# Padded keys for one step of the scores, and an earlier end of one projection group, in a fused attention and channel-mix layer

**Trace summary.** The page is one execution under the profiler, slowest core; times in us unless marked ns, Lnnn a source line. Parts: engine busy times, 40 slices in busy tenths (PEclk is TensorE's granted clock), DMA queues, the critical chain, the costliest instruction groups (busy, mean ns, idle before and its releaser), DMA issues.

```text
span 623.5 us, 14370 instructions; the slowest of 8 cores (620.9 to 623.5 us)
## 1 busy us (share of the span) xinstructions
PE 581.7 (93%) x4657; PEld 261.4 (42%) x4744; DVE 335.0 (54%) x645; ACT 406.0 (65%) x486; POOL 144.0 (23%) x227
## 2 busy tenths in 40 slices
PE   0699999999999999999899999999999999999996
PEld 0244444444444444444344444444444444444442
DVE  2467355445454534536354455678985944656106
ACT  2697678788778788777887984477047446451360
POOL 4000521211220311212213111262420802605200
PEclk9999999999999999999999999999999999999999
DMA  8964852141331421433524415961894501501103
GB/s 178 223 192 152 119 79 69 29 84 27 64 58 27 71 51 28 76 48 58 93 53 77 81 40 162 175 158 40 125 151 75 175 29 19 184 2 68 68 0 136
DMA packets 61559, 55.25 MB, mean 89 GB/s; under 512 B 39472, under 2 KB 49712, under 8 KB 61488
## 3 DMA queue, kind: packets, MB, share of 16 engines
q1 hardware_dynamic: 51840, 38.57, 23.1%
q0 software_dynamic: 9216, 14.68, 17.6%
q10 hardware_dynamic: 432, 1.08, 0.6%
HBM read 44.08 MB, written 8.39 MB: 84 GB/s over the span
## 4 chain that ended last, share of the span: by engine, by line
PE 83%; DMA 5%; DVE 4%; issue 4%; ACT 2%; SPq 1%; DVEq 0%; POOL 0%; ACTq 0%; POOLq 0%
PE psP L298 15%; PE psO L359 14%; PE psS L352 13%; PE psS L462 7%; PE psS L478 6%; PE psP L322 6%; PE psO L470 4%; PE psS L470 4%; PE psP L306 4%; DMA ax<-x 4%; PE psO L462 2%; PE psO L478 2%; PE psS L306 2%; PE psS L322 2%; ACT er L564 2%
## 5 line engine op out<-in xcount | busy, mean ns | idle before, releaser
L564 ACT ACTIVATE er<-psS 128x1024 bf16<-128x1024 f32 (+1 forms) x288 | 275.3, 977 | 79.9 <-PE psS L352 54.7
L352 PE MATMUL psS<-qt,kt 64*128 64x512 bf16 (+3 forms) x640 | 109.1, 353 | 6.1 <-ACT er L564 2.0
L873 POOL TENSOR_SCALAR_AFFINE_SELECT em<-er 128x256 bf16<-128x256 bf16 x128 | 53.9, 438 | 260.6 <-ACT er L564 236.7
L359 PE MATMUL psO<-vsb,er 128*128 128x65 bf16 x1920 | 107.0, 194 | 2.7 <-DVE aoi L691 2.7
L359 PEld LDWEIGHTS psO<-vsb,er 128*128 128x128 bf16 x1920 | 77.3, 97 | 50.2 <-issue 46.7
L632 DVE CAST qraw<-psP 128x512 bf16<-128x512 f32 x64 | 44.1, 689 | 72.5 <-PE psP L298 72.4
L352 PEld LDWEIGHTS psS<-qt,kt 64*128 64x128 bf16 x640 | 28.8, 93 | 105.4 <-issue 103.3
L298 PE MATMUL psP<-h1t,wq 128*128 128x512 bf16 x235 | 67.7, 379 | 0.6
L298 PE MATMUL psP<-h1t,wk 128*128 128x512 bf16 x232 | 65.7, 380 | 1.0
L900 POOL TENSOR_TENSOR ax<-ax,vtmp 128x512 f32<-128x512 f32 x24 | 40.2, 1706 | 82.2 <-DVE vtmp L828 82.2
L584 ACT ACTIVATE rsb<-psS 128x512 bf16<-128x512 f32 x24 | 14.3, 596 | 59.6 <-PE psS L462 53.0
(11 more groups left out here) (83 smaller groups left out, 661.3 us busy)
## 6 DMA issues: line engine op xcount, KB each, us to landing
ax<-x SPq DMA_DIRECT2D x16, 512.0 KB, 8.0
swp<-qraw SPq DMA_DIRECT2D x256, 32.0 KB, 1.9
out<-ax SPq DMA_DIRECT2D x16, 512.0 KB, 2.8
xri<-x SPq DMA_DIRECT2D x9, 512.0 KB, 5.3
wvsb<-wv POOLq DMA_DIRECT2D x16, 128.0 KB, 7.6
wk<-wk POOLq DMA_DIRECT2D x8, 256.0 KB, 5.4
wq<-wq POOLq DMA_DIRECT2D x8, 256.0 KB, 5.3
wosb<-wo POOLq DMA_DIRECT2D x8, 256.0 KB, 4.8
```

What stands on the lines that cost most here:

```text
L352: ins = t.matmul(psS[n % 2][:, 512 * h + c0:512 * h + c0 + 512 - r0], kt[p % 2][64 * h:64 * h + 64, 128 * J:128 * J + 128], qt[p % 2][64 * ...
L359: return t.matmul(psO[:, 512 * h + 65 * b:512 * h + 65 * b + 65], weights, vsb[:, 1040 * J + 130 * p + 64 * h:1040 * J + 130 * p + 64 * h ...
L564: a.activation(er[n % 4][:, :].rearrange("p (a b) -> p a b", a=2)[:, :, 0:w], psS[n % 2][:, :].rearrange("p (a b) -> p a b", a=2)[:, :, 0: ...
L873: g.affine_select(em[d][:, :].rearrange("p (a b) -> p a b", a=2), er[n % 4][:, :].rearrange("p (a b) -> p a b", a=2)[:, :, c0:c0 + 128], [ ...
```

**Timings so far.**

| what | before |
|---|---|
| time, median of 3 | 623.97 us (623.81 to 625.8) |
| the profiled execution's own time | 625.05 us |
| its span on the slowest core | 623.5 us (cores 620.9 to 623.5) |
| granted TensorE clock, by core | 0.998 to 1.0 |
| TensorE matmul (PE) busy | 581.7 us, 93% |
| TensorE weight load (PEld) busy | 261.4 us, 42% |
| ScalarE (ACT) busy | 406.0 us, 65% |
| VectorE (DVE) busy | 335.0 us, 54% |
| Pool busy | 144.0 us, 23% |
| chain of waits that ended last | PE 83%, DMA 5%, DVE 4%, issue 4%, ACT 2% |

**Computes.**

```python
def attn(x, Wq, Wk, Wv, Wo, bo):            # x is the layernormed input
    q, k, v = split_heads(x @ Wq), split_heads(x @ Wk), split_heads(x @ Wv)
    q, k = apply_rope(q), apply_rope(k)
    sim = jnp.einsum('bid,bjd->bij', q, k) * 64 ** -0.5
    sim = jnp.where(causal, sim, -jnp.inf)
    out = jnp.einsum('bij,bjd->bid', softmax(sim), v)
    return merge_heads(out) @ Wo + bo

def ffn(x, W_r, W_k, W_v, mu_r, mu_k):      # x is layernormed again
    xr, xk = mu_r * x + (1 - mu_r) * x_prev, mu_k * x + (1 - mu_k) * x_prev
    return sigmoid(xr @ W_r.T) * (jnp.square(relu(xk @ W_k.T)) @ W_v.T)

x = x + attn(layernorm(x), ...)
x = x + ffn(layernorm(x), ...)
```

**Change tried.** The scores of step k=2 of each unit no longer read the keys of a head from 64 partitions. Pool copies the 128 keys of that step into `kz`, one 128-column block per head, with the other head's 64 partitions left at zero (cleared once at the start); two such pairs of blocks alternate by unit. Each head's scores are then one matmul over 128 partitions of keys and queries. Pool copies for unit u+1 behind the masks of unit u, and waits for its own masks first; TensorE waits for both copies. In pairs 5 and 6, of whose `MATMULS` the second bracket belongs to steps 3 to 9, the eight matmuls of the last query group (`("qk", p, 7)`) are placed at steps 3 and 4 in place of steps 3, 5, 7 and 9.

```diff
-        MATMULS.append([4, 2, 2] + [5, 0, 1, 0, 1, 0, 1] + [4, 1, 1, 2, 0, 2, 2, 2, 2, 2, 2]
+        MATMULS.append([4, 2, 2] + [6, 2, 0, 0, 0, 0, 0] + [4, 1, 1, 2, 0, 2, 2, 2, 2, 2, 2]
...
+    kz = sb("kz", [128, 512], BF16, 21504)
...
-                for J, c0, r0 in blocks(ic, k):
+                if k == 2:
+                    u = TCH * p + ic
+                    t.wait_ge(s_kz, 2 * (u + 1))
+                    for h in range(2):
+                        ins = t.matmul(psS[n % 2][:, 512 * h:512 * h + 256],
+                                       kz[:, 256 * (u % 2) + 128 * h:256 * (u % 2) + 128 * h + 128],
+                                       qt[p % 2][:, 512 * ic + 256:512 * ic + 512], start=True, stop=True)
+                for J, c0, r0 in blocks(ic, k) if k != 2 else ():
...
             g.memset(bass.AP(vsb, 64, [[16640, 128], [130, 128], [1, 1]]), 1.0).then_inc(s_ones, 1)
+            g.memset(kz[:, :], 0.0).then_inc(s_ones, 1)
+
+            def pad_keys(u):
+
+                p, ic = UNITS[u]
+                g.wait_ge(s_rope, 8 * p + 2 * ic + 1)
+                if u >= 2:
+                    g.wait_ge(s_sc, U_FIRST[u - 2] + 3)
+                for h in range(2):
+                    g.tensor_copy(kz[64 * h:64 * h + 64, 256 * (u % 2) + 128 * h:256 * (u % 2) + 128 * h + 128],
+                                  kt[p % 2][64 * h:64 * h + 64, 512 * ic + 256:512 * ic + 384]).then_inc(s_kz, 1)
+                    g.wait_ge(s_kz, 2 * u + h + 1)
+
             g.wait_ge(s_h1, TT - 1)
+            g.wait_ge(s_ones, 2)
+            pad_keys(0)
             load_values(1)
...
+                if u + 1 < len(UNITS):
+                    g.wait_ge(s_msk, 4 * u + 4)
+                    pad_keys(u + 1)
                 if ic in (1, 2) and p < NP - 2:
                     g.wait_ge(s_pmm, SLOT["qk", p, 7] + 1)
```

More of the change, by code:

```diff
@@ L253, in _build_nc @@
         s_ones, s_msk, s_bias, s_add = sem("s_ones"), sem("s_msk"), sem("s_bias"), sem("s_add")
+        s_kz = sem("s_kz")
         s_tr, s_vmm, s_pmm, s_sc, s_pv, s_od = (sem("s_tr"), sem("s_vmm"), sem("s_pmm"), sem("s_sc"),
```

**Effect.** The edit hardly moved the run time (-0.28%).

| what | before | after |
|---|---|---|
| time, median of 20 runs each | 624.09 us (623.4 to 625.8) | 621.85 us (621.26 to 626.01) |
| ratio of after to before, 95% interval | | 0.9972 (0.9963 to 0.998) |
| the profiled execution's own time | 625.05 us | 626.01 us |
| its spans | 620.9 to 623.5 us | seven cores 618.0 to 619.4 us, core 2 624.0 us |

The kernel is faster by 2.2 us at the median.

What follows compares the result with a forecast made beforehand. TensorE was taken to set the pace in attention, busy 93% of the span, paying for switches between whole and half array. Sum: 623.97 - 2.9 + 0.6 - 1.0 = 620.7 us, range 618.6 to 622.6.

Steps and rivals of the forecast that it cites:

- A gain of over 0.3%: Whole kernel: faster by over 0.3%, chance 0.73; within 0.3% 0.20, slower by over 0.3% 0.07.
- 0.09 us for each unit: k=2 scores on the whole array: 0.22 us in place of 0.31 us, 2.9 us over 32 units.
- the way in: TensorE going from the whole array to half its rows before the 256-column k=2 scores: about 0.1 us.
- the way out: TensorE going back from half its rows to the whole array after the k=2 scores: 0.11 us.
- units in which a wait swallows the gain: Attention units where a wait for VectorE's division or ScalarE takes up the saving: 0.6 us taken off.
- Pool's copies: Two small new copies between masks and scores, 1.8 us available in a pair's second unit; counted as nothing.
- The feared case: Pool's two copies with waits over 2 us, delaying second units' scores 0.4 us in each of 8 pairs: 627 us.
- 1.0 us for the fillers of pairs 5 and 6: Earlier query group breaks the scores' 1.2 us wait; additional step 3 matmul falls into the division wait; 1.0 us counted.
- The 1.2 us wait for rotated queries: The one long wait of the scores in pairs 5 and 6, which the earlier query group should break: 1.2 us.

**Why the prediction was right in its mechanism and too large in its sum.**

The forecast was 620.7 us, 3.3 us below the kernel before; measured were 621.85 us, 2.2 us below, with a ratio of 0.9972 (0.9963 to 0.998). The time lies inside the range given (618.6 to 622.6 us). A gain of over 0.3% was given as the likeliest case; the medians bear it out (0.36%), the ratio does not (0.28%, and its interval has 0.3% inside). Two terms of the sum were too favourable, and a loss outside the spans of the cores was not in it.

**The main cause is shown.** The k=2 scores no longer take TensorE from the whole array to half of its rows. With the changed kernel altered in only this, the scores reading 64 partitions again from the same copies, the attention from the first to the last of these scores took 336.21 us in place of 334.15 us: 2.1 us more, of 2.2 us that the change gained in all. In pairs 0 to 4 every unit (a head pair and 512 queries) that the change had shortened by 0.10 us was back at its length of before, to 0.01 us. The time was 623.93 us, only 0.65 us below the kernel before on the same chip. The Trainium skill, page "TensorEngine Tiling (Array Packing)", section "Key Properties", states that changing the tiling mode drains TensorE; the trace agrees, with 0.10 us from a projection to the scores that are not there on the whole array.

**0.09 us for each unit** was forecast from the starts of matmuls; 0.10 us was measured. The forecast also split it rightly: the way in is saved, and the way out pays for the heads going one behind the other (0.22 us against 0.21 us).

**A term that was mis-sized is the one for units in which a wait swallows the gain**, 0.6 us taken off without a working from rows. By the trace it is 1.1 us: 32 units at 0.10 us are 3.2 us, and the two kernels that differ only in the array differ by 2.1 us. In the second unit of each of the 8 pairs VectorE comes to the division behind the evacuation of a projection that is issued ahead of the scores, so the end of the division does not move: in pair 1 it ends 2.37 us behind the start of the projections with either form of the scores. TensorE's eight waits for it grew from 2.3 to 3.1 us, the 0.8 us that those units saved. Most of the rest was lost in the units of pairs 5 and 6 that ScalarE paces, and in a wait behind the last scores of the last pair (0.46 us against 0.35 us).

**What the sum lacked is a loss outside the spans.** The time of the changed kernel is 2.0 us longer than the span of its slowest core, that of the kernel before 1.6 us, in every execution to within 0.12 us. From the first to the last k=2 scores the changed kernel is 3.2 to 3.7 us shorter on the even cores, near the 3.3 us forecast, and 2.4 us on three of the four odd ones; the time fell by 2.2 us. Of this difference 0.4 us is the part outside the spans, which no row read for the forecast could show; where it comes from, and what the remaining few tenths are, stays open.

**Pool's copies were counted as free, and nearly are.** A copy takes 0.29 us at the median, the pair of them about 0.7 us; in the tightest unit they end 0.25 us ahead of the scores, and no wait is put down to them. The forecast gave them 1.8 us in which Pool was idle; by the trace before, Pool's next mask began 1.50 us behind the last, 0.33 us ahead of the scores. The feared case, over 2 us for two copies, did not come. But with the copies the second units of pairs 5 and 6 took 7.93 us against 7.83 us without them, the fillers and the half-row scores being the same. There the scores wait for ScalarE, and start later behind the end of that wait. The kernel without copies (first fence) and with them (second), PE on core 1, pair 6:

```profile
336.96 0.40 PE L352 MATMUL psS<-qt,kt 64*128 64x384 bf16 x4 [0.18 <-ACT er L564]
...
337.88 0.29 PE L352 MATMUL psS<-qt,kt 64*128 64x256 bf16 x2 [0.17 <-ACT er L564]
```

```profile
337.51 0.39 PE L363 MATMUL psS<-qt,kt 64*128 64x384 bf16 x4 [0.18 <-ACT er L575]
...
338.53 0.28 PE L358 MATMUL psS<-qt,kz 64*128 64x256 bf16 x2 [0.28 <-ACT er L575]
```

From one step's scores to the next it is 0.92 us and 1.02 us. The copies had ended 4 us earlier, so it is not their lateness. That it is the second semaphore, taken up only behind the first, is argued and not shown.

**1.0 us for the fillers of pairs 5 and 6 was too much on top of the padded keys.** On top of the padded keys the moved fillers brought 0.4 us from the first to the last k=2 scores (334.56 to 334.15 us) and 0.5 us on the median core; alone, in the kernel before, they brought 1.7 us (622.92 us against 624.58 us). Two things were missed. The 1.2 us wait for rotated queries was not the same on every core: before the change pair 5 took 39.6 us on the odd cores and 40.3 to 40.9 us on the even ones, and with the padded keys alone it took 39.5 us on every core, so that most of this wait was already gone without the fillers: VectorE's own wait for the half-swap of these queries was 3.8 us on core 2 before, and 0.8 us with the padded keys alone. Why the padded keys alone end it was not tried. And the second units of pairs 5 and 6 became longer, 7.70 to 8.03 us: 0.13 us by the fillers alone, 0.10 us with the copies, 0.10 us with the whole array, each read from two kernels that differ in it alone. There ScalarE sets the pace, and with half of the rows the way in had been hidden in the wait for it: TensorE waits 0.28 us for ScalarE in front of the next unit's k=2 scores with either form. What the fillers do bring is that Pool no longer stands in front of a weight load (5.4 us before, 4.3 us with the padded keys alone) and comes late to the masks, for which TensorE waited 0.5 us.

**What to carry to other kernels.**

Read what a matmul costs from the start of one to the start of the next: the busy time of the scores hardly changed, and what was gained lay between them and the projections. Two half-array matmuls side by side beat two whole-array ones in a row only where their columns take longer than the way in and out: at 256 columns the whole array won by 0.10 us, at 512 columns behind a projection it broke even, and behind 65-column products it lost 0.06 us. Before adding up such a saving over all places, strike out those with a wait behind them whose end is set by something earlier. And hold the spans of the cores beside the time: here 0.4 us of what the spans gained was lost outside them.

**What the runs showed of the hardware.**

The way from the whole array to half of its rows cost 0.10 us behind matmuls of 512 columns and 0.05 us behind six matmuls of 65 columns. That it depends on what stands before was not expected: a kernel with one more step of 512-column scores on the whole array, behind such products, was 1.8 us longer from the first to the last k=2 scores, where break-even had been expected. With the same done for a step behind projections it was 0.3 us longer, nearly all of it in pairs 5 and 6.

The part of the time outside the spans was 2.0 us for the three kernels with copies to one padded buffer and 1.5 to 1.6 us for the kernel before, the one with the fillers alone and the two with a second padded buffer; within a kernel it varied by no more than 0.12 us. What sets it was not tried.
